# Fifteen of 32 expert pairs' down products in three fp32r passes, and the shared expert first

### Which function is being tuned?

```python
xn = layernorm(x)                          # 512 x 128
s = mamba2_block(xn)                       # projection, conv, chunked scan, gated RMS norm, W_out
shared = silu(xn @ Ws_up) @ Ws_down        # 128 -> 64 -> 128
aff = xn @ centroids.T                     # 64 experts
idx = top_k(aff + biases, 8)
w = sigmoid(aff at idx); w = w / (sum(w) + 1e-8)
cw = zeros(T, 64); cw[t, idx] += w
h = silu(einsum('td,edf->etf', xn, W_up))  # every expert, f = 64
y = einsum('etf,efd->etd', h, W_down)
routed = einsum('etd,te->td', y, cw)
out = x + s * silu(shared + routed)
```

### Which lines change?

Fifteen steps of each window (9 to 18, 19, 21, 23, 25, 27) make their down product from high and low parts in three fp32r passes. ScalarE makes the high part of `prod` by a copy, VectorE (ten steps) or GpSimd (five) the low part by a subtraction; the parts stand in rings of five. The down weights of these pairs are split once, in the first window. The shared expert becomes step 0: its up weights stand twice side by side, so the hidden values fill 128 partitions; ScalarE rounds them, VectorE replaces the second half by what rounding lost, and two fp32r passes with the doubled down weights do its product. The hidden banks turn by one per window, the spreads get four buffers and move to slots 32 and 33 of the window before, and some slots are set anew. The diff, cut:

```diff
-DEPTH = 7
+DEPTH, PARTS = 7, 5
+LOW_BY_VECTOR = [9, 10, 11, 12, 13, 14, 15, 16, 17, 18]
+LOW_BY_POOL = [19, 21, 23, 25, 27]
+SPLIT = sorted(LOW_BY_VECTOR + LOW_BY_POOL)
...
-        DOWN_SLOT = [2, 3, 4, 4, 6, 7, 7, 9, 11, 12, 12, 13, 15, 16, 16, 18, 19, 20, 20, 20, 24, 24, 24, 25, 26,
-                     27, 30, 31, 31, 32, 33, 35, 35]
+        DOWN_SLOT = [2, 3, 4, 4, 5, 7, 7, 9, 11, 12, 13, 14, 15, 16, 17, 18, 19, 20, 21, 23, 24, 25, 25, 26, 27, 29,
+                      30, 31, 31, 32, 33, 35, 35]
...
-"spread": [0, 1, 3, 4]
+"spread": [32, 32, 33, 33]
...
+        def make_low(eng, b, p, done):
+            k = SPLIT.index(p)
+            high_ready.wait(eng, b, k)
+            after_parts_use(eng, b, k)
+            eng.tensor_tensor(pl[:, k % PARTS, :], prod[:, p % DEPTH, :], ph[:, k % PARTS, :].bitcast(F32),
+                              ALU.subtract).then_inc(done.sem, 1)
...
+        def u_bank(b, p):
+            return bank[U_BANK[(b + p) % len(U_BANK)]]
...
@@ gpsimd: enter, experts
+                for j in range(J):
+                    yield WHEN["spread"][j]
+                    da_step.wait(pool, b)
+                    filled["between"].wait_previous(pool, b, j)
...
+                    if p - 1 in LOW_BY_POOL:
+                        make_low(pool, b, p - 1, low_by_pool)
...
@@ scalar: activate, experts
+                if p == 0:
+                    u_read.wait(act, b, 0)
+                    down_done.wait_previous(act, b, 0)
+                    act.activation(shared[:, :], hid[:, :], ACT.Copy).then_inc(shared_high_ready.sem, 1)
+
+            def high(b, p):
+                k = SPLIT.index(p)
+                prod_ready.wait(act, b, p)
+                after_parts_use(act, b, k)
+                act.activation(ph[:, k % PARTS, :], prod[:, p % DEPTH, :], ACT.Copy).then_inc(high_ready.sem, 1)
...
+                    if p - 1 in SPLIT:
+                        high(b, p - 1)
...
+                yield DOWN_SPLIT_AT[0]
+                act.wait_ge(s_down_split, 16)
+                act.activation(dn_hi[...], land_split, ACT.Copy).then_inc(s_down_hi, 1)
...
@@ vector: weigh, experts
+                if p == 0:
+                    shared_high_ready.wait(dve, b)
+                    dve.tensor_tensor(shared[F:2 * F, :], u_bank(b, 0)[F:2 * F, :], shared[F:2 * F, :].bitcast(F32),
+                                      ALU.subtract).then_inc(prod_ready.sem, 1)
+                    return
...
+                    if p - 2 in LOW_BY_VECTOR:
+                        make_low(dve, b, p - 2, low_by_vector)
...
@@ tensor: down
+                if p == 0:
+                    pe.matmul(bank[Y_BANK][:, :], ws_lo[:, :], shared[:, :], start=True, stop=False)
+                    pe.matmul(bank[Y_BANK][:, :], ws_hi[:, :], shared[:, :], start=False, stop=False).then_inc(down_done.sem, 1)
+                    return
+                if p in SPLIT:
+                    k = SPLIT.index(p)
+                    wait_low(pe, b, p)
+                    mm3(bank[Y_BANK][:, :], dn_hi[:, k, :], dn_lo[:, k, :], ph[:, k % PARTS, :], pl[:, k % PARTS, :],
+                        start=False, stop=False).then_inc(down_done.sem, 1)
+                    return
+                k = WHOLE.index(p)
+                pe.matmul(bank[Y_BANK][:, :], dn[:, k, :], prod[:, p % DEPTH, :], start=False, stop=(p == NP))
```

More of the change, by code:

```diff
@@ L69, in build @@
     N = (w_proj.shape[1] - 2 * DI - H - E) // 3
-    F = ws_up.shape[1]
+    F = ws_up.shape[1] // 2
     NP = E // 2
@@ L91, in build @@
         up_hi, up_lo = sb("up_hi", [P, NP + 1, P], F32R), sb("up_lo", [P, NP + 1, P], F32R)
-        dn = sb("dn", [P, NP + 1, D])
+        NS = len(SPLIT)
+        WHOLE = [p for p in range(1, NP + 1) if p not in SPLIT]
+        NW = len(WHOLE)
+        dn = sb("dn", [P, NW, D])
+        dn_hi, dn_lo = sb("dn_hi", [P, NS, D], F32R), sb("dn_lo", [P, NS, D], F32R)
+        ws_land = sb("ws_land", [P, D])
+        ws_hi, ws_lo = sb("ws_hi", [P, D], F32R), sb("ws_lo", [P, D], F32R)
         wp_hi, wp_lo = sb("wp_hi", [P, w_proj.shape[1]], F32R), sb("wp_lo", [P, w_proj.shape[1]], F32R)
@@ L125, in build @@
         da_hi, da_lo = sb("da_hi", [P, J, H], F32R), sb("da_lo", [P, J, H], F32R)
-        spread_hi, spread_lo = sb("spread_hi", [P, 2, H, P], F32R), sb("spread_lo", [P, 2, H, P], F32R)
+        spread_hi, spread_lo = sb("spread_hi", [P, J, H, P], F32R), sb("spread_lo", [P, J, H, P], F32R)
         cum = sb("cum", [P, 2 * J * H])
@@ L143, in build @@
         prod = sb("prod", [P, DEPTH, T])
+        ph, pl = sb("ph", [P, PARTS, T], F32R), sb("pl", [P, PARTS, T], F32R)
+        shared = sb("shared", [P, T], F32R)
         gate_t = sb("gate_t", [P, T])
-        landing = sb("landing", [P, 3, NP // 4 * P])
+        landing = sb("landing", [P, 2, NP // 4 * P])
         x_res = sb("x_res", [P, T])
@@ L174, in build @@
                 "score": [8, 10, 14, 19], "y": [12, 15, 19, 22], "delta": [12, 15, 19], "ygt": [17, 19, 22, 25],
-                "outp": [19, 22, 24, 30], "xnt": [15], "tok": [20, 20, 20, 21], "cwt": [29]}
-        DOWN_SLOT = [2, 3, 4, 4, 6, 7, 7, 9, 11, 12, 12, 13, 15, 16, 16, 18, 19, 20, 20, 20, 24, 24, 24, 25, 26,
-                     27, 30, 31, 31, 32, 33, 35, 35]
-        WHEN = {"cum": [4], "taps": [2, 3, 3, 4, 4, 5], "xc": [5, 7], "spread": [0, 1, 3, 4], "decay": [6], "stats": [12],
-                "xn": [15], "xl": [16], "dt": [22], "dt_exp": [23], "dt_rest": [31], "route": [22, 23],
+                "outp": [18, 22, 24, 30], "xnt": [16], "tok": [20, 20, 20, 21], "cwt": [29]}
+        DOWN_SLOT = [2, 3, 4, 4, 5, 7, 7, 9, 11, 12, 13, 14, 15, 16, 17, 18, 19, 20, 21, 23, 24, 25, 25, 26, 27, 29,
+                      30, 31, 31, 32, 33, 35, 35]
+        WHEN = {"cum": [4], "taps": [2, 3, 3, 4, 4, 5], "xc": [5, 7], "spread": [32, 32, 33, 33], "decay": [6], "stats": [12],
+                "xn": [15], "xl": [17], "dt": [22], "dt_exp": [23], "dt_rest": [31], "route": [22, 23],
                 "sigmoid": [23, 24, 25, 26, 27, 27, 28]}
@@ L237, in build @@
         s_setup = sem("setup_made")
+        s_down_split = sem("split_down_weights_landed")
+        s_down_hi, s_down_lo = sem("down_high_parts_made"), sem("down_low_parts_made")
+        s_shared_hi, s_shared_lo = sem("shared_down_high_made"), sem("shared_down_low_made")
         s_passed = sem("lone_waits_passed")
@@ L274, in build @@
         u_filled, u_read = signal("up_in_psum", NQ), signal("hidden_ready", NQ)
-        prod_ready = signal("weighted_hidden_ready", NP)
+        prod_ready = signal("weighted_hidden_ready", NQ)
+        high_ready = signal("high_part_ready", NS)
+        low_by_vector = signal("low_part_by_vector_ready", len(LOW_BY_VECTOR))
+        low_by_pool = signal("low_part_by_pool_ready", max(1, len(LOW_BY_POOL)))
+        shared_high_ready = signal("shared_high_part_ready", 1)
         down_done = signal("down_product_done", NQ)
@@ L300, in build @@
         UP_HIGHS_LATER, UP_LOWS_LATER = [4, 6], [1, 6, 9]
+        DOWN_SPLIT_AT = [11, 12]
         WARM, KEEP_WARM = 9, {"transposes": 5, "routing": 18, "spread": 7}
@@ L335, in after_use, with wait_low, after_parts_use @@
         def after_use(eng, b, p):
-            if p >= DEPTH:
-                down_done.wait(eng, b, p - DEPTH)
-            else:
-                down_done.wait_previous(eng, b, max(q for q in range(NQ) if (q - p) % DEPTH == 0))
+            q = p - DEPTH if p >= DEPTH else max(q for q in range(1, NQ) if (q - p) % DEPTH == 0)
+            b = b if p >= DEPTH else b - 1
+            if q in SPLIT:
+                wait_low(eng, b, q)
+            else:
+                down_done.wait(eng, b, q)
+        def wait_low(eng, b, p):
+            if p in LOW_BY_POOL:
+                low_by_pool.wait(eng, b, LOW_BY_POOL.index(p))
+            else:
+                low_by_vector.wait(eng, b, LOW_BY_VECTOR.index(p))
+        def after_parts_use(eng, b, k):
+            if k >= PARTS:
+                down_done.wait(eng, b, SPLIT[k - PARTS])
+            else:
+                down_done.wait_previous(eng, b, SPLIT[max(m for m in range(NS) if (m - k) % PARTS == 0)])
+        def make_low(eng, b, p, done):
[4 more added lines that the diff above has]
+                              ALU.subtract).then_inc(done.sem, 1)
         def first(b):
@@ L353, in build @@
         QUARTER = NP // 4
-        land = [prod[:, 0:2, :].rearrange("p a t -> p (a t)"), landing[:, 0, :],
-                landing[:, 1, :], landing[:, 2, :]]
+        land = [prod[:, 0:2, :].rearrange("p a t -> p (a t)"), decay[:, 0:2, :, :].rearrange("p a h t -> p (a h t)"),
+                landing[:, 0, :], landing[:, 1, :]]
+        land_split = landing[:, :, :].rearrange("p a t -> p (a t)")[:, 0:NS * D]
         land_proj = mix[:, :, :, :].rearrange("p a h t -> p (a h t)")[:, 0:WP]
-        land_su = gate_t[:, 0:F]
+        land_su = gate_t[:, 0:2 * F]
+        def u_bank(b, p):
+            return bank[U_BANK[(b + p) % len(U_BANK)]]
```

(122 more changed lines are left out.)

### What did one profiled run look like?

One profiled execution on the slowest core, in us unless ns is written; L12 is line 12 of the kernel. 1 busy time (PEld: TensorE's weight loads), 2 busy tenths in 40 slices (PEclk: granted clock), 3 DMA queues, 4 the chain that ended last, 5 costly groups with the idle time before them and its releaser, 6 DMA issues.

```text
span 591.0 us, 8143 instructions
## 1 busy us (share of the span) xinstructions
PE 574.6 (97%) x2382; PEld 388.1 (66%) x2382; DVE 381.4 (65%) x928; ACT 299.3 (51%) x608; POOL 247.1 (42%) x309
## 2 busy tenths in 40 slices
PE   6799999999999999999999999999999999999996
PEld 5667766677566775667756667667766667566763
DVE  3968575774857657666666756577485774855543
ACT  3673364734556353752638337382464734465332
POOL 2337413563154532635324551346414563163540
PEclk9899999999999999999999999999999999999999
DMA  7454415533156321663235432543415522165320
GB/s 270 182 187 143 151 47 186 161 118 132 46 200 190 125 84 55 211 194 125 73 120 175 142 125 72 183 143 114 158 37 188 207 97 87 54 223 195 109 72 18
DMA packets 28972, 79.80 MB, mean 135 GB/s; under 512 B 3265, under 2 KB 9601, under 8 KB 28673
## 3 DMA queue, kind: packets, MB, share of 16 engines
q1 hardware_dynamic: 28272, 79.05, 38.9%
q10 hardware_dynamic: 656, 0.24, 0.2%
HBM read 76.13 MB, written 3.15 MB: 134 GB/s over the span
## 4 chain that ended last, share of the span: by engine, by line
PE 87%; POOL 7%; issue 4%; ACT 1%; DVE 1%; DMA 1%; PEldq 0%; POOLq 0%; DVEq 0%
PE bank L1159 35%; PE bank L995 11%; PE bank L997 11%; PE bank L996 11%; PE bank L1101 5%; POOL spread_hi L483 4%; POOL spread_lo L483 3%; PE bank L1085 2%; PE bank L1105 2%; PE bank L1110 2%; PE bank L1069 1%; PE bank L1055 1%; PE bank L1077 1%; PE bank L1064 1%; PE bank L1056 1%
## 5 line engine op out<-in xcount | busy, mean ns | idle before, releaser
L1159 PE MATMUL bank<-prod,dn 128*128 128x512 f32 x528 | 256.4, 593 | 0.0
L935 DVE TENSOR_TENSOR prod<-bank,cwb 128x512 f32<-128x512 f32 x256 | 170.3, 682 | 104.5 <-ACT bank L671 82.7
L671 ACT ACTIVATE bank<-bank 128x512 f32<-128x512 f32 x256 | 142.6, 581 | 60.8 <-PE bank L997 60.3
L995 PE MATMUL bank<-xl,up_hi 128*128 128x512 f32 (+1 forms) x264 | 148.0, 561 | 0.3 <-DVE prod L935 0.3
L1159 PEld LDWEIGHTS bank<-prod,dn 128*128 128x128 f32 x528 | 98.0, 189 | 59.2 <-issue 45.1
L997 PE MATMUL bank<-xh,up_hi 128*128 128x512 f32 (+1 forms) x264 | 104.1, 394 | 0.0
L996 PE MATMUL bank<-xh,up_lo 128*128 128x512 f32 (+1 forms) x264 | 103.7, 393 | 0.0
L483 POOL TENSOR_TENSOR spread_hi<-upper,da_hi 128x512 fp32r<-128x512 f32 x32 | 39.6, 1239 | 119.4 <-DVE da_lo L792 94.7
L495 POOL TENSOR_TENSOR mix<-decay,smask 128x512 f32<-128x512 f32 x32 | 41.9, 1309 | 101.3 <-DVE smask L873 101.2
L995 PEld LDWEIGHTS bank<-xl,up_hi 128*128 128x128 f32 (+1 forms) x264 | 49.5, 188 | 33.6 <-issue 21.4
L996 PEld LDWEIGHTS bank<-xh,up_lo 128*128 128x128 f32 (+1 forms) x264 | 49.7, 188 | 24.2 <-issue 21.1
(11 more groups left out here) (129 smaller groups left out, 723.9 us busy)
## 6 DMA issues: line engine op xcount, KB each, us to landing
cwb<-cw_rows SPq DMA_DIRECT2D x128, 512.0 KB, 4.3
x_tok<-x SPq DMA_DIRECT2D x8, 256.0 KB, 2.9
dn<-w_down SPq DMA_DIRECT2D x2, 1024.0 KB, 12.2
x_res<-x_t SPq DMA_DIRECT2D x8, 256.0 KB, 2.7
out<-S SPq DMA_DIRECT2D x8, 256.0 KB, 4.3
landing<-w_up SPq DMA_DIRECT2D x3, 512.0 KB, 9.0
cw_rows<-cws SPq DMA_DIRECT2D x16, 64.0 KB, 2.1
prod<-w_up SPq DMA_DIRECT2D x1, 512.0 KB, 7.3
```

What stands on the lines that cost most here:

```text
L671: act.activation(hid[:, :], hid[:, :], ACT.Silu).then_inc(u_read.sem, 1)
L935: dve.tensor_tensor(prod[:, p % DEPTH, :], bank[U_BANK[p % len(U_BANK)]][:, :], cwb[:, i % BLOCKS, p % 2, :], ALU.mult)\
L995: pe.matmul(out_, lhs_hi, rhs_lo, start=start, stop=False)
L1159: pe.matmul(bank[Y_BANK][:, :], dn[0:n, p, :], prod[0:n, p % DEPTH, :], start=(p == 0), stop=(p == NP)).then_inc(down_done.sem, 1)
```

### How fast was the old version?

| | |
|---|---|
| time, median of 3 runs | 595.92 us (593.07 to 596.68) |
| the profiled execution's own time | 593.77 us |
| its span in the profile | 591.0 us |
| mean granted TensorE clock | 0.996 |
| TensorE matmul (PE) busy | 574.6 us, 97% of the span |
| TensorE weight load (PEld) busy | 388.1 us, 66% |
| VectorE (DVE) busy | 381.4 us, 65% |
| ScalarE (ACT) busy | 299.3 us, 51% |
| GpSimd (POOL) busy | 247.1 us, 42% |
| chain that ended last | PE 87%, POOL 7%, issue 4%, ACT 1%, DVE 1%, DMA 1% |

### Did it help?

New time over old: 1.0079, so slower.

| | before | after |
|---|---|---|
| time, median of 14 runs each | 593.99 us | 598.66 us |
| ratio after / before, 95% interval | | 1.0079 (1.0062 to 1.0096) |
| the profiled execution's own time, span | 593.77, 591.0 us | 597.18, 595.3 us |
| mean granted TensorE clock | 0.996 | 0.987 |

A forecast was written before the change was run, and what follows sets the result against it. TensorE was taken to bound the kernel: 596 us, less 26 saved, plus 6 for waits behind VectorE and one or two for splitting the down weights, gives 578 us, with 8 chances in 10 between 566 and 592.

The forecast's parts named there:

- TensorE bounds the kernel, and 22 us are taken from its stream: Down products: fifteen split pairs in each of eight windows save 18.6 us, the shared expert's two fp32r passes 3.1.
- The spreads one window earlier save 4 us.: Spreads move into the window before; TensorE waited 5.4 us for them in total, of which 4 us were counted.
- A copy of 0.6 us for each split pair costs nothing, because ScalarE has room.: Each split pair adds a ScalarE copy of 0.6 us or so; ScalarE was busy 37.5 of 75 us.
- VectorE comes to some 9 of 9 us in the steps with lows, and TensorE loses 0.8 us per window by it.: VectorE, sometimes late with the weighting that frees a hidden bank, makes TensorE wait 0.8 us per window, 6 us.
- A low costs about 0.68 us, like the weighting of the same shape.: Ten lows per window on VectorE, each at about the weighting's 0.68 us.
- The split of the down weights costs one or two us, once.: In the first window, splitting the down weights costs one or two us.
- the 26 us that were to come off the path: All savings together: 18.6 us from split pairs, 3.1 from the shared expert, 4 from the spreads.
- The strongest way to the other side: VectorE fills in steps 9 to 18, delaying prod; TensorE loses over 3.5 us per window; about 602 us; slower 0.08.

### Why was the prediction wrong?

The prediction was 578 us, 18 us less than the 596 it started from; 598.66 us was measured, 4.7 us more than the 593.99 of the kernel before. The main cause is the ten lows that VectorE makes in each window (the subtractions that give the low parts), in steps where it has no time to spare. With those ten cut to 64 of 512 columns, and every wait, copy and TensorE pass kept, the kernel took 586.62 us instead of 598.66, and a full window (one of the six between the first sequence's and the last one's) 68.17 instead of 69.82 us. A cost at the start comes on top: the first window became 11.5 us longer, where one or two us were priced for the split of the down weights. Shared out over the windows, the forecast's terms take 2.5 us from each and put 1.5 back on the first: the first window missed that by 12.5 us, the six full ones by 10.5 together, and the last did 0.5 better. The lows have a part in the first window too: the early weights brought back 5.1 us of it with full lows, 8.5 with short ones.

Point by point:

- *TensorE bounds the kernel, and 22 us are taken from its stream (0.155 us for each split pair, 0.39 for the shared expert, in eight windows).* Right in size, where the other engines keep up. By that sum a full window should fall by 2.7 us, from 70.52 to 67.8; with VectorE's lows cut short it fell to 68.17. Five pairs with lows by GpSimd and the shared expert first should save 1.17 us; with those alone, and the split weights fetched early, the window took 69.37 us, 1.15 less.
- *The spreads one window earlier save 4 us.* No run tells this apart. TensorE's waits for them fell from 5.4 to 2.5 us in all, so the traces show 2.9 us of it. The window with five split pairs leaves nothing of it beside the passes, but it also holds a new wait of 0.5 us for ygt, which could hide it.
- *A copy of 0.6 us for each split pair costs nothing, because ScalarE has room.* The size was right (0.63 us). But the room was read over the whole window: from 296 to 302 us ScalarE was busy for 5.94 of 6 us, a copy stands in its list before ygt, a tile of the scan, and TensorE waits 0.5 us for that in seven windows. The wait is new, and it stayed in every changed kernel; no run took that copy out, so that it causes the wait is read from the order alone.
- *VectorE comes to some 9 of 9 us in the steps with lows, and TensorE loses 0.8 us per window by it.* This step failed: the mechanism was named, and its size was wrong. VectorE was busy for 17.7 of 18 us there. With the weights fetched early a full window took 69.80 us with fifteen split pairs and 69.37 with five, although TensorE's stream is 1.55 us longer with five: making the parts of the ten pairs costs 2.0 us per full window, more than their passes save. Cutting VectorE's lows short alone gives back 1.65. Two things were missed. The stretches that were read held 12.0 of 18 us of VectorE's work, but the 18 us as far into a window as the lows after held 13.6, and eight lows of 0.68 us on top make 19 us of 18. And an engine that is full is late not only with the weighting it was watched for; everything behind it in its list comes late as well. New waits of TensorE stood at the scan, for its tiles xdt and state, 0.5 and 0.6 us in each window, and both vanish with short lows.
- *A low costs about 0.68 us, like the weighting of the same shape.* The median was 0.678 us, the mean 0.821: 16 of the 80, two in a full window, took 1.24 to 1.48 us. Each of these overlaps a GpSimd instruction and ends 0.54 to 0.56 us after it: the 1.25 us low at 287.38 us, for one, 0.55 us after GpSimd's own low, which ran from 286.81 to 288.08. That is 1.4 us of VectorE's time per window, worked out as 10 times 0.143 us, that the price left out. With the lows cut short two in a full window still took 1.00 and 1.24 us, and 1.65 of the 2.0 us came back all the same, so these waits alone make at most 0.35 us of it. Whether the lows cost through VectorE's time or also by holding up GpSimd (busy for 314.4 us, 294.3 with short lows) stays open.
- *The split of the down weights costs one or two us, once.* This step failed too. TensorE waited 9.0 us in one piece, because the weights' transfer had to wait for the buffer of the up weights, ScalarE waited for the transfer with the hidden values behind it, and VectorE for those; then TensorE ran the next 5 us at a granted clock of 0.56. Fetched early into space of their own and split two to three slots sooner, the weights let the first window end 5.1 us earlier and the kernel take 593.08 us. What was left came from waits for `prod` behind the early split (5.5 us in that window) and from the lows; with short lows as well, the first window was 2.7 us longer than before, and the kernel took 579.09 us. That this is near 578 is luck: half of VectorE's time on the lows is left out there (33.7 us instead of 66.4), and the forecast had counted 6 us for it. Of the 26 us that were to come off the path, 14.6 came off.
- *The strongest way to the other side: VectorE fills up and TensorE loses over 3.5 us per window, 602 us.* The right engine, and a time near the measured one, by another course: 2 us per full window for the ten pairs, and the first window's 11.5 us, which that sentence did not have.

The last window agrees with this. It has no next sequence to normalise, project and route, so VectorE has more room: it was busy for 16.4 of 18 us where the lows fall (546 to 564 us). That window gained 3.0 us, about what the passes alone give (2.7), while the full windows gained 0.7; with short lows it gained 3.5.

### What carries over to other kernels?

Work moved off the engine that sets the time is free only as long as the engine that takes it has room in the same steps. Read its load in those very steps (17.7 of 18 us here), not over the window (54 of 70 us), and count what stands behind the new work in its list. Before a saving per window is multiplied, look at what must happen once before the first use: a transfer that waits for a reused buffer, with other engines' in-order lists behind it, can cost more than a window's passes save: 5.6 us came back when it was moved here, against 2.7.

### What did the runs show of the hardware?

A subtraction of two SBUF tensors on VectorE can stand still while GpSimd works. In the kernel with short lows and early weights a low of 64 columns took 0.2 to 0.3 us in 62 of 80 cases, but one that began beside GpSimd's took 1.24. VectorE's timeline, then GpSimd's:

```profile
272.49 0.22 DVE L388 TENSOR_TENSOR pl<-prod,ph 128x64 fp32r<-128x64 f32 x1
...
273.63 1.24 DVE L388 TENSOR_TENSOR pl<-prod,ph 128x64 fp32r<-128x64 f32 x1
```

```profile
273.50 1.28 POOL L388 TENSOR_TENSOR pl<-prod,ph 128x512 fp32r<-128x512 f32 x1 [1.86 <-ACT ph L736]
```

GpSimd's ends at 274.78, VectorE's at 274.87 us. It goes the other way as well: in the changed kernel GpSimd's xw at 270.89 us, begun beside a full low, took 1.06 us; in the kernel with short lows and late weights the one at 267.22 us, beside a short low, took 0.62. The profile books such a wait as busy time, so a mean above the median (821 against 678 ns for the full lows) is where to look for it. The Trainium skill, page "SBUF — State Buffer", section "Who interferes with whom", says that a VectorE instruction with two SBUF inputs and a GpSimd instruction that reads SBUF exclude each other for the whole of the first one; this trace agrees, with the 1.24 us above.

TensorE's granted clock fell to 0.50 during its 9.0 us wait and was 0.56 over the 5 us that followed. In the kernel with early weights it stayed at 1.00 from 50 to 60 us, through waits of at most 1.8 us.
